# ScalarE empties the window bank at the head of a group of gathers, not between its third and fourth index copy

**Profiler page.** The page is one execution under the profiler, slowest core; times in us unless marked ns, Lnnn a source line. Parts: engine busy times, 40 slices in busy tenths (PEclk is TensorE's granted clock), DMA queues, the critical chain, the costliest instruction groups (busy, mean ns, idle before and its releaser), DMA issues.

```text
span 4714.7 us, 104549 instructions
## 1 busy us (share of the span) xinstructions
PE 3466.1 (74%) x20688; PEld 2810.6 (60%) x20691; DVE 2686.6 (57%) x6964; ACT 1156.1 (25%) x3868; POOL 2404.4 (51%) x2346
## 2 busy tenths in 40 slices
PE   4777687888888877777777777777777774848872
PEld 1233366767777755655656656666666664847862
DVE  7654355555555547766666665555555455982336
ACT  0112122222222211222222223333333222531121
POOL 0000067666666646667777766676666661004520
PEclk8887689899888988888777787888878886978986
DMA  2011244444444532222333334444444441637730
GB/s 83 31 51 56 74 121 128 130 137 141 142 138 137 152 107 66 70 70 81 89 95 94 101 104 129 124 124 125 128 128 128 124 130 58 216 115 222 213 96 14
DMA packets 478385, 526.90 MB, mean 112 GB/s; under 512 B 96596, under 2 KB 398238, under 8 KB 474670
## 3 DMA queue, kind: packets, MB, share of 16 engines
q1 hardware_dynamic: 252780, 246.52, 16.6%
q0 software_dynamic: 85824, 199.51, 15.8%
q10 hardware_dynamic: 139746, 80.46, 5.8%
HBM read 399.82 MB, written 126.39 MB: 112 GB/s over the span
## 4 chain that ended last, share of the span: by engine, by line
PE 33%; issue 18%; DMA 18%; POOL 16%; DVE 9%; ACT 2%; DVEq 2%; ACTq 1%; SPq 1%; POOLq 1%
POOL msg_r L638 16%; DMA msg_r<-y_tab,idx_r 14%; PE psum L1630 6%; PE psum L1707 4%; PE psum L1818 2%; DMA msg_r<-x_tab,idx_r 2%; PE psum L1549 2%; PE psum L1580 2%; PE psum L1719 2%; PE psum L1783 1%; PE psum L1625 1%; PE psum L1582 1%; DVE h_t L1420 1%; PE psum L1819 1%; PE psum L1561 1%
## 5 line engine op out<-in xcount | busy, mean ns | idle before, releaser
L638 POOL DMA_INDIRECT msg_r<-y_tab,idx_r x2160 | 2245.4, 1040 | 1661.2 <-issue 1161.7
L715 ACT COPY idx_r<-row_i 128x1 int32 x2142 | 397.3, 191 | 1960.0 <-DMA msg_r<-y_tab,idx_r 1382.6
L1630 PE MATMUL psum<-shot_r 128*128 128x200 f32 x2604 | 703.6, 419 | 55.9 <-DVE shot_r L1158 55.3
L1134 DVE TENSOR_SCALAR hot_r<-iota,edge_g 128x128 f32<-128x128 f32 x1602 | 458.7, 358 | 342.6 <-PE psum L1819 273.0
L1150 DVE SCALAR_TENSOR_TENSOR shot_r<-edge_f,win_base,iota 128x600 bf16<-128x600 f32 x434 | 366.6, 845 | 503.3 <-PE psum L1625 207.4
L1630 PEld LDWEIGHTS psum<-shot_r 128*128 128x128 f32 x2604 | 562.3, 241 | 73.5 <-DVE shot_r L1158 72.9
L1707 PE MATMUL psum<-hot_r,msg_r 128*128 128x128 f32 x2880 | 476.3, 307 | 165.5 <-DMA msg_r<-y_tab,idx_r 162.9
L1818 PE MATMUL psum<-msg_r,shot_r 128*128 128x128 f32 x1440 | 372.7, 347 | 251.7 <-DMA msg_r<-y_tab,idx_r 148.5
L1707 PEld LDWEIGHTS psum<-hot_r,msg_r 128*128 128x128 f32 x2880 | 392.2, 207 | 239.2 <-DMA msg_r<-y_tab,idx_r 185.0
L1818 PEld LDWEIGHTS psum<-msg_r,shot_r 128*128 128x128 f32 x1440 | 263.3, 228 | 325.4 <-DMA msg_r<-y_tab,idx_r 193.9
L1783 PE MATMUL psum<-hot_r,msg_r 128*128 128x128 f32 x1440 | 320.4, 349 | 168.4 <-DMA msg_r<-y_tab,idx_r 153.3
(11 more groups left out here) (315 smaller groups left out, 4693.9 us busy)
## 6 DMA issues: line engine op xcount, KB each, us to landing
msg_r<-in_attr SPq DMA_DIRECT2D x882, 64.0 KB
h_t<-count_tab SPq DMA_DIRECT2D x25, 1600.0 KB, 6.6
w_tab<-shot_r ACTq DMA_DIRECT2D x385, 100.0 KB
count_tab<-shot_r ACTq DMA_DIRECT2D x385, 100.0 KB
h_t<-w_tab SPq DMA_DIRECT2D x24, 1600.0 KB
msg_r<-y_tab,idx_r POOLq DMA_INDIRECT x2160
xn<-heavy_tab SPq DMA_DIRECT2D x76, 320.0 KB
y_tab<-y_s SPq DMA_DIRECT2D x25, 640.0 KB, 2.9
```

The source lines that it names most:

```text
L638: pool.indirect_dma_start(out=msg_r[:, q, 0:width], out_offset=None, in_=table, in_offset=bass.IndirectOffsetOnAxis(ap=idx_r[:, q:q + 1], ...
L715: nc.scalar.copy(idx_r[:, q:q + 1], of[:, q:q + COLS - U + 1][:, bass.ds(c0, 1)]).then_inc(s_idx[k], 1)
L1134: last = V.tensor_scalar(out=hot_r[:, q, :], in0=iota[:, 0:P], scalar1=edge_g[:, DST, q:q + 1], scalar2=edge_g[:, plane, q:q + 1], op0=ALU ...
L1630: last = T.matmul(win_ps, low_f[:, i, :], weighted_f[:, i, :], start=False, stop=False)
```

**Timings so far.**

- time, median of 3 runs: 4727.79 us
- lowest, highest: 4713.93, 4732.39 us
- profiled execution, its own time: 4716.47 us
- its span: 4714.7 us
- TensorE (matmuls) busy: 3466.1 us, 74%
- VectorE busy: 2686.6 us, 57%
- GpSimd busy: 2404.4 us, 51%
- ScalarE busy: 1156.1 us, 25%
- chain that ended last: PE 33%, issue 18%, DMA 18%, POOL 16%, DVE 9%, ACT 2%

**Task.**

```python
N = 3125; E = 100000; R = 5      # nodes, edges sorted by dst, relations
# layer 0, three convolutions (256, 128 and 128 wide rows); the kernel applies W before the gather
agg = segment_sum(h[src], dst * R + etype, n * R)      # then / count, einsum with W, + x @ root + bias
...
# layer 1: edge_e = exp(-leaky_relu(s1[src] + s2[dst])); segment_sum(edge_e[:, None] * h[dst], src)
...
# layer 2: agg = segment_sum(edge_weight[:, None] * x[row], col); agg @ W.T + b
```

**Patch.** In every group of the three passes ScalarE takes the window block out at q = 0, before the first of the six index copies, where it did so at q = 3, between the third and the fourth. In pass 2 the plain one-hot of the second half was made ahead of the window block and is now made behind it and behind three index copies.

```diff
@@ -743,7 +743,7 @@
                 for q in range(U):
                     if k == 2 and q % UH == 0:
                         plain_ones(b, q // UH)
-                    if q == UH:
+                    if q == 0:
                         window_out_of_psum()
                     if chunk is not None:
                         next_row(k, of, c0, before16, q)
```

**After the run.** The edit cost 3.2% of the run time.

The changed kernel takes 4871.63 us (median of ten runs, 4855.96 to 4885.07) beside 4719.35 us for the kernel before (ten runs, 4688.11 to 4732.39). The ratio is 1.0325 with a 95% interval of 1.03 to 1.0349: slower by 3.25%.

A forecast was written before the change was run, and what follows sets the result against it. It took the passes to be bound by a loop of TensorE's block and sums with GpSimd's gathers. Half of 240 to 310 us (120 to 155) plus 10 us made about 145 us slower: 4870 us, range 4765 to 4975.

The forecast's parts named there:

- a loop of block, sums and gathers: In the passes: TensorE's block and sums alternate with GpSimd's gathers and set the time; GpSimd waits 294 times, 410 us.
- the groups whose messages land after the close: Groups where the block would go out in time that ScalarE idled, so nothing changes.
- 170 to 220 of the groups: Of 360 groups, those whose messages land before the block is closed, estimated from 292.6 us of ScalarE's waits.
- this term: First-half gathers start 1.2 to 1.6 us later, waiting for ScalarE's index copies; at 1.4 us each, 240 to 310 us.
- the handing over: Between ScalarE's index copies and GpSimd's first-half gathers: moves the start from about 2016.1 to 2016.5.
- What of it reaches the end: About half the later gathers lengthens the kernel, since the loop spans two groups: 120 to 155 us.
- its sum of 145 us: Total predicted loss over the three passes, late gathers and pass 2's late one-hot together: about 145 us.
- Pass 2's one-hots: The second half's plain one-hot comes behind block and three index copies, holding up TensorE's sums in some groups: 10 us.
- 2.43 us on ScalarE as one piece: In the group shown, time from the block's first copy to the next index copy, delaying the first half's indices.
- The other side: GpSimd's pace or VectorE's one-hots set the loop, and earlier bank release helps TensorE: 4700 us; chance of faster 0.05.

**Why the prediction was right, and where its steps were off.**

**The cause.** The changed kernel is 3.25% slower (1.03 to 1.0349) because ScalarE issues the two stores of the window block ahead of the first three index copies, for which GpSimd's next gathers wait. With the two copies out of the bank left at the head of the group and only the stores put back behind the third index copy, the kernel took 4690 us beside 4872 changed and 4710 before (0.9951, 0.9929 to 0.9974). With those stores one place further forward, ahead of the third copy, it took 4798. In the trace of the change 199 of the 357 switches from one group to the next were released by an index copy, where none was before, and GpSimd's idle time at the switches rose from 484 to 685 us.

**What bounds the passes.** The prediction read from GpSimd's waits for TensorE (294 waits, 410 us) that a loop of block, sums and gathers sets the time. That held: the passes grew by 152.5 us, the rest of the kernel by none, and ScalarE with its queue went from 3% to 9% of the chain that ended last. It said that nothing changes in the groups whose messages land after the close: in the 158 switches that no index copy released, GpSimd's idle time went from 126.6 to 129.3 us.

**How many groups.** It took 170 to 220 of the groups to have their messages landed before the close, from 292.6 us of ScalarE's waits for it. 199 switches came out.

**How long the hold-up is.** It laid GpSimd's start by ScalarE's route at 1.2 to 1.6 us after TensorE's, from one group, and 240 to 310 us in all. In the trace before, GpSimd starts 0.84 us after TensorE's sum of the third chunk where that sum releases it; in the changed kernel's 199 switches it started 2.35 us after it on average: 1.51 us later each, 301 us in all. So this term was right. It is not to be read from the idle time, which grew by only 201 us: part of the delay was made good before it could show there, as TensorE's sums came earlier against GpSimd's last gathers. Inside the term two pieces were off. For the handing over from the third index copy to GpSimd it allowed up to 0.4 us, and the least seen is 0.79. So in one group of pass 1 GpSimd started 3.63 us after the first copy out of the bank, where 3.0 to 3.4 was forecast, and TensorE's own release came 0.34 us later there than in the group that the forecast read, for its matmuls ran more slowly.

**What of it reaches the end.** It let half through, 120 to 155 us. 152.5 of 301 us did, 51%. With the stores between the second and the third index copy it was 83 of 196 us, 42%, and with the changed order in passes 0 and 1 alone 99 of 244 us, 41%. So half is near in size. Its reason, that the loop spans two groups, no run tests. What the trace of the change shows is where the 152.5 us lie: 201 us more idle time at the switches, 41 us less in the gathers themselves (2245.4 to 2204.5 us over 2160 of them) and 8 us less in the pauses between them.

**What it left out.** It put nothing for TensorE's clock. In pass 1, which lost most (74.6 us), the granted clock was 0.77 instead of 0.80 and TensorE's matmuls were busy for 41 us more; with the stores put back behind the third copy they were at 0.81 and 808.0 us. Some of the half that reached the end may have come this way, so the agreement of that step is in part luck. The closeness of the whole is luck as well: 4870 us started from 4728, the median of three runs, where ten gave 4719, and its sum of 145 us was 7 us short.

**Pass 2's one-hots.** 10 us were allowed for the second half's plain one-hot coming late. TensorE's waits for it rose from 24.9 to 127.2 us, yet with both one-hots made ahead of the block pass 2 was only 15 us shorter in its trace, the whole kernel 4847.6 us. That is near the forecast, though a pass can differ by 12 us between the traces of two kernels with the same time, and most of that wait is slack. With the changed order in passes 0 and 1 alone the kernel took 4828 us, so pass 2 holds some 40 of the loss.

**Which part of the block's work.** The prediction treated 2.43 us on ScalarE as one piece. It isn't. With only the wait for TensorE's close moved to the head the kernel took 4720 us (1.0019, 0.9992 to 1.0045), though ScalarE then waited 1136.7 us in front of its index copies: GpSimd waits for that same close by way of TensorE. In the changed kernel the index copies began 2.22 us after the first copy out of the bank; with the stores put back behind the third index copy they began 0.63 us after it, and ScalarE's route is then level with TensorE's. So the stores, with the wait and the register work around them, add 2.22 - 0.63 = 1.59 us, and these are the loss. The Trainium skill (DMA: Bandwidth & Descriptors, "Issuing engines are not separate DMA queues") says of the time that a sequencer takes to start a transfer that it "is usually small relative to the DMA itself". The trace agrees: in one group of pass 1 the issues took 0.34 and 0.32 us, and the packets of the two stores moved over 1.31 us. What an issue costs here is set by what stands behind it on the same engine, not by its ratio to the transfer.

**The other side.** The forecast's way to a faster time was slack in GpSimd's own pace and an earlier release of the bank. It did not come with the change as made. What is open: the kernel with the stores put back is 0.5% faster than the one before. In it the two copies and the release of the bank come earlier, and the copies no longer stand ahead of the last three index copies; which of these brings the gain was not tried.

**What to carry to other kernels.**

When one engine serves two others in turn, look for the signal that each of them waits for and count what stands ahead of it in the program: here that was the third index copy, and moving two stores by one place, from behind it to ahead of it, cost 107 us (4690 to 4798). A wait for an event that the consumer also waits for by another route was free, however large it looked in the profile (1136.7 us); work behind that event was not, once it took longer than the consumer's other route (1.78 us in one group of pass 1). To size such a hold-up, take the consumer's start against the moment at which the other route would have released it (1.51 us each here), and not the growth of its idle time (1.0 us each). So split a helper into the part that others wait for and the part that nobody does, and put the second behind the next signal.

**What the runs showed of the hardware.**

- Two stores issued by ScalarE, 0.34 and 0.32 us in the records, kept its datapath idle for 1.49 us in one group of pass 1 (at the least 1.47 us over the 357 groups of the changed kernel), more than twice their sum. The pieces between them (0.28, 0.19 and 0.36 us) hold records of ScalarE's sequencer for semaphores and registers, which the profile's page does not count as busy.
- Index copies began 0.63 us after the start of two copies of 0.52 and 0.42 us, so successive small copies overlapped on ScalarE (the second began 0.30 us after the first).
- GpSimd began a gather at the least 0.79 us after the index copy that released it had ended, and at the least 0.83 us after the matmul that released it.
- A gather of 128 rows mostly took 0.94 to 1.0 us (1556 of 2160 before) or about 1.3 us, with some 220 between 1.0 and 1.25; in the changed kernel 1608 took under 1 us. What sets the longer kind was not tried.
- Six matmuls of 128x200 took 2.31 us at a granted clock of 0.50 and 1.28 us at 1.00, nine microseconds apart in pass 1 of the changed kernel.
